# Dispatch stage: split three-product logits, issued ahead of the previous tile's transposes

## Time and profile before

| what | value |
| --- | --- |
| median of 3 runs | 4383.23 us |
| lowest and highest | 4376.25 and 4396.19 us |
| profiled execution | 4378.12 us |
| its span | 4376.5 us, mean granted TensorE clock 0.951 |
| PE busy | 3868.7 us, 88% of the span |
| VectorE (DVE) busy | 2814.0 us, 64% |
| ScalarE (ACT) busy | 1888.5 us, 43% |
| GpSimd (POOL) busy | 1384.8 us, 32% |

### The profile page before, as it was taken

How to read it: one execution, slowest core, us unless ns; L and a number is a source line. 1 busy time by engine, 2 the same in 40 slices (tenths; PEclk the granted TensorE clock), 3 DMA queues, 4 the chain that set the end, 5 groups by cost and what they waited for, 6 DMA issues and landing times. The chain is left out here.

```text
span 4376.5 us, 85520 instructions
## 1 busy us (share of the span) xinstructions
PE 3868.7 (88%) x26448; PEld 2736.9 (63%) x26448; DVE 2814.0 (64%) x5176; ACT 1888.5 (43%) x3625; POOL 1384.8 (32%) x1724
## 2 busy tenths in 40 slices
PE   8959999999956999979989989999787875999998
PEld 5534444444423666669988877887566664677776
DVE  7968877777624555424434445665567675788887
ACT  4527777777733444336441113444232322333333
POOL 5532222222201332300000002221454543677776
PEclk9969999999978999989999999999899998999999
DMA  6874555544221232222227753444433332111111
GB/s 216 281 184 82 90 90 88 87 80 84 55 80 72 98 116 99 81 86 105 87 95 242 239 184 123 143 143 135 130 101 95 104 99 59 39 56 54 53 53 51
DMA packets 399195, 476.79 MB, mean 109 GB/s; under 512 B 91793, under 2 KB 302353, under 8 KB 397906
## 3 DMA queue, kind: packets, MB, share of 16 engines
q1 hardware_dynamic: 396754, 464.82, 37.9%
q0 software_dynamic: 2176, 8.39, 0.6%
HBM read 269.60 MB, written 201.88 MB: 108 GB/s over the span
## 5 line engine op out<-in xcount | busy, mean ns | idle before, releaser
L706 ACT ACTIVATE at_pt<-at_st 128x512 f32<-128x512 f32 x1152 | 625.4, 596 | 219.0 <-PE at_st L621 204.6
L743 DVE TENSOR_REDUCE at_parts<-at_sm 128x8 f32<-128x1024 f32 x320 | 390.4, 1220 | 154.8 <-PE at_sm L604 100.9
L573 POOL TENSOR_SCALAR_AFFINE_SELECT at_pt<-at_pt 128x256 f32<-128x256 f32 x512 | 198.9, 406 | 720.6 <-ACT at_pt L706 720.6
L621 PEld LDWEIGHTS at_st<-at_qs,at_ks 64*128 64x128 f32 x1536 | 134.9, 191 | 380.4 <-ACT at_pt L706 335.2
L621 PE MATMUL at_st<-at_qs,at_ks 64*128 64x512 f32 (+3 forms) x1536 | 294.8, 421 | 77.5 <-ACT at_pt L706 52.8
L741 DVE TENSOR_REDUCE at_parts<-at_sm 128x2 f32<-128x1024 f32 x256 | 312.6, 1221 | 32.2 <-PE at_sm L597 28.5
L638 PE MATMUL at_o<-at_pt,at_vs 128*32 128x512 f32 (+3 forms) x3072 | 327.8, 515 | 0.7 <-ACT at_nmt L695 0.4
L597 PE MATMUL at_sm<-at_ks,at_qs 48*128 48x128 f32 (+3 forms) x2304 | 275.3, 327 | 42.8 <-DMA at_ks<-s_qk_parts 28.2
L910 POOL TENSOR_TENSOR di_lg<-di_lg,di_mb 128x1024 f32<-128x1024 f32 x64 | 162.3, 2575 | 455.2 <-ACT di_mb L1032 455.2
L2135 DVE SCALAR_TENSOR_TENSOR rt_acc<-rt_p_r,rt_gt,rt_acc 128x256 f32<-128x256 f32 x512 | 247.1, 483 | 83.1 <-PE rt_p_r L2006 69.2
L597 PEld LDWEIGHTS at_sm<-at_ks,at_qs 48*128 48x128 f32 x2304 | 199.8, 202 | 89.0 <-DVE at_parts L743 42.9
(11 more groups left out here) (232 smaller groups left out, 8404.4 us busy)
## 6 DMA issues: line engine op xcount, KB each, us to landing
s_qk_parts<-pr_part_t SPq DMA_DIRECT2D x64, 512.0 KB, 5.0
s_ec_t<-di_ect SPq DMA_DIRECT2D x64, 512.0 KB, 2.6
mx_ect<-s_ec_t SPq DMA_DIRECT2D x64, 512.0 KB, 3.6
at_qs<-s_qk_parts SPq DMA_DIRECT2D x192, 128.0 KB, 4.3
at_ks<-s_qk_parts SPq DMA_DIRECT2D x192, 128.0 KB, 7.0
s_o_t<-at_ot SPq DMA_DIRECT2D x64, 256.0 KB, 2.3
mx_ot<-s_o_t SPq DMA_DIRECT2D x64, 256.0 KB, 3.8
s_v<-pm_vp SPq DMA_DIRECT2D x64, 256.0 KB, 2.3
```

The lines of the kernel that those rows point to most:

```text
L621: mm = pe.matmul(st[(2 * n + par) % 3][:, at:at + w], ks[u][half(par, 64), r, j * P:j * P + P], qs[u][half(par, 64), r, q0:q0 + w], start= ...
L706: ac.activation(pt[n % NP][:, par], st[(2 * n + par) % 3][:, :], ACT.Exp, scale=DH ** -0.5) \
L743: ve.tensor_reduce(to[:, :, at:at + 3 * step_of + 1:step_of], sm[m % 2][:, :, :].rearrange("p a (x n) -> p a x n", n=P), AX.X, ALU.max).th ...
```

```diff
@@ -787,9 +787,10 @@
         emb = ph.sb("emb", [P, E, D])
         sq = ph.sb("sq", [P, D])
         ss = ph.sb("ss", [P, E])
-        sn_t = ph.sb("sn_t", [P, 2, E * P])
+        sn_t = ph.sb("sn_t", [P, 2, 2, E * P], F32R)
         xs = [ph.sb(f"xs{u}", [P, TILES, D + 1]) for u in range(2)]
         xt = [ph.sb(f"xt{u}", [P, TILES, 2, P]) for u in range(2)]
+        xw = ph.sb("xw", [P, 2, 2, 2, P], F32R)
         lg = [ph.sb(f"lg{u}", [P, TILES, E * P]) for u in range(3)]
         ec = ph.sb("ec", [P, 2, E, P])
         ect = ph.sb("ect", [P, 2, E, P])
@@ -812,6 +813,9 @@
         prep_v = ph.sem("prep_v")
         prep_a = ph.sem("prep_a")
         prep_p = ph.sem("prep_p")
+        prep_l = ph.sem("prep_l")
+        x_hi = ph.event("x_hi")
+        x_lo = ph.event("x_lo")
         xt_in = [ph.event(f"xt_in{u}", 16) for u in range(2)]
         xs_in = [ph.event(f"xs_in{u}", 16) for u in range(2)]
         l_done = ph.event("l_done")
@@ -903,11 +907,25 @@
             for u in range(2):
                 gp.memset(xs[u][:, :, D:D + 1], 1.0).then_inc(ones_set, 1)
 
-            for b in range(B):
-                gp.wait_ge(*mb_copied(b + 1))
+            def keep_lo(t):
+                b, n = t // N, t % N
+                gp.wait_ge(*x_hi(t + 1))
+                gp.tensor_tensor(xw[:, t % 2, 1], xt[b % 2][:, n], xw[:, t % 2, 0], ALU.subtract).then_inc(x_lo.sem, 1)
+
+            def below_max(b, n):
+                if n == 0:
+                    gp.wait_ge(*mb_copied(b + 1))
+                gp.wait_ge(*l_copied(b * N + n + 1))
+                gp.tensor_tensor(lg[b % 3][:, n], lg[b % 3][:, n], mb[:, :], ALU.subtract).then_inc(ld_done.sem, 1)
+
+            keep_lo(0)
+            for s in range(B + 1):
+                c = widest_in(s)
                 for n in range(N):
-                    gp.wait_ge(*l_copied(b * N + n + 1))
-                    gp.tensor_tensor(lg[b % 3][:, n], lg[b % 3][:, n], mb[:, :], ALU.subtract).then_inc(ld_done.sem, 1)
+                    if s * N + n + 1 < B * N:
+                        keep_lo(s * N + n + 1)
+                    if c is not None:
+                        below_max(c, n)
 
         @block.tensor
         def _(pe):
@@ -916,12 +934,12 @@
 
             for e in range(E):
                 pe.wait_ge(prep_v, 2 * E + 3 + e)
-                if e:
-                    pe.wait_ge(prep_a, e + 1)
+                if e > 1:
+                    pe.wait_ge(prep_l, e - 1)
                 for c in range(2):
-                    mm = pe.transpose(tp[:, c], emb[:, e, c * P:c * P + P], ident[:, :])
+                    mm = pe.transpose(tp[:, 4 * (e % 2) + c], emb[:, e, c * P:c * P + P], ident[:, :])
                 mm.then_inc(prep_p, 1)
-            pe.wait_ge(prep_a, E + 1)
+            pe.wait_ge(prep_l, E)
 
             def turn_ec(b, n):
                 pe.wait_ge(*ec_done(b * N + n + 1))
@@ -933,7 +951,6 @@
             def logits(s, n):
                 into = ring(s, n + 1 if n else 0)
                 if n == 0:
-                    pe.wait_ge(*xt_in[s % 2](s // 2 + 1))
                     pe.wait_ge(*l_copied(s * N - 1))
                 elif n == 1:
                     pe.wait_ge(*l_copied(s * N + 1))
@@ -941,10 +958,13 @@
                     pe.wait_ge(*mb_copied(s))
                 else:
                     pe.wait_ge(*l_copied(s * N + n - 1))
+                pe.wait_ge(*x_lo(s * N + n + 1))
                 for c2 in range(2):
-                    for c in range(2):
-                        mm = pe.matmul(into[:, 4 * c2:4 * c2 + 4], xt[s % 2][:, n, c],
-                                       sn_t[:, c, c2 * 512:c2 * 512 + 512], start=c == 0, stop=c == 1)
+                    for m, (p, q) in enumerate(((0, 0), (0, 1), (1, 0))):
+                        for c in range(2):
+                            mm = pe.matmul(into[:, 4 * c2:4 * c2 + 4], xw[:, n % 2, p, c],
+                                           sn_t[:, q, c, c2 * 512:c2 * 512 + 512], start=m == 0 and c == 0,
+                                           stop=m == 2 and c == 1)
                 mm.then_inc(l_done.sem, 1)
 
             def turn_run(b):
@@ -986,12 +1006,12 @@
                 b, c, d = logits_in(s), widest_in(s), slots_of(s)
                 for n in range(N):
                     turned = (c, N - 1) if n == 0 else (b, n - 1)
+                    if b is not None:
+                        logits(b, n)
                     if turned[0] is not None:
                         if s >= 3:
                             pe.wait_ge(*slt_copied((s - 3) * E + (n or N) - 1 + (N if n else 0)))
                         turn_ec(*turned)
-                    if b is not None:
-                        logits(b, n)
                     if n == 0:
                         if c is not None:
                             turn_run(c)
@@ -1011,7 +1031,7 @@
             ac.activation(ss[:, :], ss[:, :], ACT.Sqrt).then_inc(prep_a, 1)
             for e in range(E):
                 ac.wait_ge(prep_p, e + 1)
-                ac.activation(sn_t[:, :, e * P:e * P + P], tp[:, 0:2], ACT.Copy).then_inc(prep_a, 1)
+                ac.activation(sn_t[:, 0, :, e * P:e * P + P], tp[:, 4 * (e % 2):4 * (e % 2) + 2], ACT.Copy).then_inc(prep_a, 1)
 
             def logit_tile(b, n):
                 ac.wait_ge(*l_done(b * N + n + 1))
@@ -1020,6 +1040,13 @@
                 ac.activation(lg[b % 3][:, n], ring(b, n + 1 if n else 0)[:, :, :].rearrange("p e s -> p (e s)"), ACT.Copy,
                               scale=rho[:, b * N + n:b * N + n + 1]).then_inc(l_copied.sem, 1)
 
+            def keep_hi(t):
+                b, n = t // N, t % N
+                if n == 0:
+                    ac.wait_ge(*xt_in[b % 2](b // 2 + 1))
+                ac.wait_ge(*l_done(t - 1))
+                ac.activation(xw[:, t % 2, 0], xt[b % 2][:, n], ACT.Copy).then_inc(x_hi.sem, 1)
+
             def exp_row(b, n):
                 ac.wait_ge(*nmc_ready(b * N + n + 1))
                 ac.wait_ge(*ec_turned(b * N + n - 1))
@@ -1041,10 +1068,13 @@
                 ac.wait_ge(*slt_stored[m % 2](b * (E // 2) + m // 2))
                 ac.activation(slt[:, m % 2], tp[:, 4 * (m % 2):4 * (m % 2) + 2], ACT.Copy).then_inc(slt_copied.sem, 1)
 
+            keep_hi(0)
             for s in range(STEPS_D + 1):
                 b, c, d = logits_in(s), widest_in(s), slots_of(s)
                 for n in range(N):
                     if b is not None:
+                        if s * N + n + 1 < B * N:
+                            keep_hi(s * N + n + 1)
                         logit_tile(b, n)
                     if n and d is not None:
                         copy_slot(d, n - 1)
@@ -1082,6 +1112,10 @@
             for e in range(E):
                 ve.wait_ge(prep_v, E + 3 + e)
                 ve.tensor_tensor(emb[:, e], emb[:, e], gam[:, :], ALU.mult).then_inc(prep_v, 1)
+            for e in range(E):
+                ve.wait_ge(prep_a, e + 2)
+                ve.tensor_tensor(sn_t[:, 1, :, e * P:e * P + P], tp[:, 4 * (e % 2):4 * (e % 2) + 2],
+                                 sn_t[:, 0, :, e * P:e * P + P], ALU.subtract).then_inc(prep_l, 1)
 
             def copy_ect(b, n):
                 ve.wait_ge(*ec_turned(b * N + n + 1))
```

## The result

| | before | after |
| --- | --- | --- |
| median of 6 runs each | 4380.51 us | 4353.27 us |
| lowest and highest | 4376.25 and 4396.19 us | 4347.8 and 4363.82 us |
| profiled span | 4376.5 us | 4346.2 us |
| mean granted clock | 0.951 | 0.955 |

The account below looks back on a forecast made before the run. The dispatch stage was taken as bound by a closed loop per tile in the first two batches and by a full PE afterwards. -56 + 28 + 4 = -24 took 4383 to about 4358 us, 8 in 10 between 4328 and 4392.

Parts of the forecast that it names:

- Step 1: First two batches: logits and scaled copy leave the loop, 9.1 us a tile becoming some 5.5, about -56 us.
- Step 2: Full batches: a tile's logits go from 3.62 us in 8 passes to 2.80 in twelve split products, -0.8 us.
- Step 3: Full batches: slot transposes wait for VectorE's copy of the shared PSUM tile, some 1.4 us a tile; net +0.6.
- Step 4: Dispatch stage: splitting the slot embeddings adds about 4 us, once.
- Step 5: Dispatch stage: the added ScalarE copy and POOL subtraction fit into idle time.
- The rival: First two batches gain only 2 us a tile through a new loop; full batches' clock drops; 4400 us.

## Why the forecast of 25 us less was right, and which terms were off

The forecast was 4358 us from 4383 (-25), and 27 us were measured. Its two main terms had the right sign and cause. The gain was put 13 us too small and the loss 8 us too small, and a small term was off by 5; these misses partly cancel, so that the sum came this close is in part luck. In the profiled executions the stage itself took 31.9 us less, where the forecast's terms add up to 24.

**Main cause.** Issuing a tile's logits ahead of the last tile's transposes has two effects. In the first two batches, where PE has nothing else to do, it takes logits and scaled copy out of the loop that paces a tile: 8.6 to 10.0 us a tile became 4.7 to 5.0, and the stretch fell from 161.6 to 92.7 us. In the other six batches it puts the slot transposes right behind a tile's transposes in the same PSUM tile, and PE waits for VectorE's copy: 1.41 us, 46 times, 64.7 us. The split products win back less than half of that, so these batches rose from 398.4 to 434.2 us. With the order changed alone, over fp32 products, the kernel took 1.0006 of the time before (95.0 and 463.8 us in the two stretches): the order's gain and loss cancel, and the 27 us of the whole change are close to the 24 that the split alone gave (4359.54 us against 4383.65). With the split and the new order only in the first two batches it took 4291.88 us, 0.9789 of the time before, and the other six batches 368.9 us: the loss there is the order's.

**Step 1, the loop of the first two batches, -56 us: the mechanism right, the size 13 too small.** It took 145 us for 16 tiles as the starting point. That window ended before the stretch did; cut at the first slot product it is 161.6 us, 10.1 a tile. (145 less 16 times 5.5 is 57, not 56.) The 5.5 us a tile forecast for after was 92.7 / 16 = 5.8 (4.72 inside the first batch and 4.7 to 5.0 inside the second; the first tile and the turn between the batches take more).

**What that step left out: the clock.** The forecast read a granted clock of 0.84 and gave it no term, and put the whole gain down to the loop. A clock of 0.84 is a mix of 1.2 and 2.4 GHz: PE's work is broken by a wait of 3.6 us for the exponential in nearly every tile, and 8 passes took 5.3 us in one tile and 3.6 in the next. With matmuls that nobody reads put into those pauses of the kernel before, the clock was 0.98 and the stretch 142.2 us: up to 19 of the 69 us are clock, the rest is the loop. The Trainium skill, "TensorE: Matmul & The Clock Gate", section "HAM oscillation — how this bites in real kernels", describes a kernel whose bursts of matmuls are split by waits and start each time at the lower rate. This trace agrees in part: the logits of the first two batches took up to 5.4 us behind such waits (6.1 in the very first tile), but four of the sixteen tiles took 3.6, three of them behind a wait of 3.6 us.

**Step 2, products, -0.8 us a tile: too much.** It priced twelve products at 0.233 us each, from another stage. They took 3.04 us in a row of twelve, 0.25 each. With the split alone the full batches fell by 29.5 us over 47 tiles, 0.63 a tile, which is the term's right size. From the start of the first to the start of what follows the last, a row of twelve took 2.88 us, 0.24 each. By the figure for 512 columns at the full rate that the Trainium skill states in "TensorE: Matmul & The Clock Gate", section "Wait — 56ns, not 53.3ns?", 215.7 ns from start to start, twelve would take an estimated 2.6 us; the measured 2.88 decides. Why they stay above it was not tried.

**Step 3, the exposed copy, 1.4 us a tile: right.** Measured 1.41 us. Net of the cheaper products the full batches lost 0.76 us a tile where 0.6 was forecast, and 35.8 us where 28 was.

**Step 4, splitting the slot embeddings, +4 us: wrong in sign.** From the stage's first load to the first logits it took 25.5 to 25.6 us in the three kernels with unsplit embeddings, and 24.4 to 25.1 in the four with split ones. The same edit gives the transposes of the embeddings two halves of the PSUM tile in turn, so they need not wait for every copy; that this is what pays for the subtraction is argued, and was not tried alone.

**Step 5, the added copies fit into idle time: right but for the second batch.** POOL's part is made a tile ahead, and in the full batches PE never waited for it. In the second batch PE waited for it seven times, 5.8 us in all, which cost the loop little (4.7 to 5.0 us a tile where the first batch had 4.7).

**The rival** (the split closes a new loop, so that the first two batches gain only 2 us a tile, and pauses lower the clock in the full batches, 4400 us) did not come: the loop measured 4.72 us with the split in it, the first two batches gained 4.3 us a tile, and the clock of the full batches stayed at 1.00 with pauses of 1.41 us. The split can go along with a lower clock, though, elsewhere. With the split alone and the old order, the clock of the first two batches fell from 0.84 to 0.70, and they took 166.2 us, 4.6 more than with the dearer fp32 products. With unread matmuls added in the pauses of that kernel the clock was 0.97 and the stretch 131.8 us, so the clock is what ate the gain; that it fell because the shorter products left PE less work between its pauses is argued.

## What to carry to other kernels

An order of issue is right for one regime of a pipeline, not for all of it: price it where the engine waits and again where the engine is full, and let the first steps have another order than the rest (here 4292 us in place of 4353). When work between two writers of the same buffer moves away, the copy that it had covered comes into view; look for the buffer's next writer, not only for the moved work. Where an engine waits on a loop, a cheaper operation may give nothing back if the granted clock falls with it (here 166.2 us in place of 161.6): read the granted clock of the stretch before and after.

## What the runs showed of the hardware

Adding work made a kernel faster: with the split products in the old order, 160 matmuls of 128x512 whose result nobody reads, in pauses of 3.6 us, raised the granted clock of a stretch from 0.70 to 0.97 and shortened it from 166.2 to 131.8 us. Pauses of 1.41 us once a tile, between some 7.8 us of work, left the clock at 1.00; pauses of 3.6 us in a tile of about 10 us did not. From start to start, at a clock near 1.00, an fp32 product of 512 columns, which shows as two records, took 0.43 us for each of them (8 records in 3.44) and an fp32r product one of 0.24 (12 in 2.88), so three fp32r products for one fp32 product saved 16%, not more.
